# Graph attention: score tiles from scaled float16 pairs of keys and queries, with key buffers of each head's own

### Which function is being tuned?

```python
# x: (4096, 256), adj: (4096, 4096) of 0 and 1, 8 heads, key size 64
adj = jnp.maximum(adjacency_matrix, jnp.eye(n))
keys    = jnp.einsum('nj,hjk->hnk', node_matrix, Wks)
queries = jnp.einsum('nj,hjk->hnk', node_matrix, Wqs)
values  = jnp.einsum('nj,hjk->hnk', node_matrix, Wvs)
atts = jnp.einsum('hqk,hmk->hqm', queries, keys) / key_dim ** 0.5
atts = atts - 1e+16 * (1.0 - adj)[None, :, :]
atts = jax.nn.softmax(atts, axis=-1)
y = jnp.einsum('hqm,hmk,hko->qo', atts, values, Wo)
out = _layernorm(x + y, axis=-1)
```

### What was edited?

Keys and queries are scaled by a bound on their size (the sum of the absolute weights of a head's column times the largest absolute entry of x, a head's largest column), so that each is a pair of float16 values, first and second. A score tile is now the product of the queries' pair with the keys' first part, held twice on the 128 partitions, plus the same with the keys' second part. The scale is undone in the exponential, whose scale becomes a per-head value read from SBUF at a register's address, and in the bias. Both heads' keys have buffers of their own, in four pieces each; a head's pieces are issued between the DMA transposes of a row. The mask's constant goes from 1e16 to 1e28.

```diff
-        self.k_sb = sb("k_sb", [P, N], F32R)
-        self.q_sb = [sb(f"q_sb{h}", [P, G], F32R) for h in range(2)]
-        self.kx_sb = [sb(f"kx_sb{h}", [P, N], BF16) for h in range(2)]
-        self.qx_sb = [sb(f"qx_sb{h}", [P, G], BF16) for h in range(2)]
+        self.s_scale = sb("s_scale", [P, H])
+        self.n_scale = sb("n_scale", [P, H])
+        self.q_sb = [sb(f"q_sb{h}", [P, G], F16) for h in range(2)]
+        self.k_sb = [[sb(f"k_sb{h}{s}", [P, N], F16) for s in range(2)] for h in range(2)]
...
 def load_q
-    sp.dma_start(sh.q_sb[h][own, :].bitcast(F32), q_scr[p, own, cols]).then_inc(sh.qk_in[h], 16)
     for s in range(2):
-        sp.dma_start(sh.qx_sb[h][s * DK:(s + 1) * DK, :], qx_scr[p, s, own, cols]).then_inc(sh.qk_in[h], 16)
+        sp.dma_start(sh.q_sb[h][s * DK:(s + 1) * DK, :], q_scr[p, s, h * DK:(h + 1) * DK, bass.ts(g, QB * P)])\
+            .then_inc(sh.q_in[h], 16)
...
 projections, tensor
+            def sums():
+                pe.wait_ge(ones_set, 1)
+                pe.wait_ge(w_seen, 4)
+                for k in range(2):
+                    for c in range(CD):
+                        nc.tensor.matmul(ps_p[k][:], ones[:], kq_abs[k][:, c, :], start=(c == 0), stop=(c == CD - 1))
...
             for n in range(CHUNKS):
                 turn_x(n)
-            scales()
+                if n == 1:
+                    sums()
+            greatest()
...
 projections, scalar
-                    nc.scalar.activation(high[t % RING][:], ps_p[t % 4][:], ACT.Copy,
-                                         scale=(1.0, -(DK ** -0.5))[t % 2]).then_inc(high_done, 1)
-                    nc.scalar.activation(short[t % RING][:], ps_p[t % 4][:], ACT.Copy,
-                                         scale=(1.0, -(DK ** -0.5))[t % 2]).then_inc(short_done, 1)
+                    nc.scalar.activation(first[t % RING][:], ps_p[t % 4][:], ACT.Copy,
+                                         scale=kq_inv[:, t % 2, t // 2:t // 2 + 1]).then_inc(first_made, 1)
...
 attention, sync
-            def load_cross(p, h):
-                for s in range(2):
-                    sp.dma_start(kx_sb[h][s * DK:(s + 1) * DK, :],
-                                 scr["kx"][p, s, h * DK:(h + 1) * DK, :]).then_inc(qk_in[h], 16)
-
-            def load_k(i, p, chunks):
-                for c in chunks:
-                    sp.wait_ge(scored, RS * i + (RS - S_ROW + c + 1))
-                    sp.sem_inc(sp_held, 1)
-                    sp.dma_start(k_sb[:, c * S_W:(c + 1) * S_W].bitcast(F32), scr["k"][p, :, c * S_W:(c + 1) * S_W])\
-                        .then_inc(k_in[c], 16)
+            def load_k(p, h, n):
+                part, copy = n // 2, n % 2
+                sp.dma_start(k_sb[h][part][copy * DK:(copy + 1) * DK, :],
+                             scr["k"][p, part, h * DK:(h + 1) * DK, :]).then_inc(k_in[h], 16)
...
                 def last_row_loads(n):
+                    if new_v:
+                        load_k(p, 1, n)
...
                 def second_row_loads(n):
+                    if new_k:
+                        load_k(nxt[0], 0, n)
...
                 def third_row_loads(n):
...
-                    if new_k:
-                        load_k(i, nxt[0], (2 * n, 2 * n + 1))
...
 attention, tensor, scores
-                nc.tensor.matmul(ps_s[s % S_RING][:], q_sb[h][:, b * P:(b + 1) * P], k_sb[:, c * S_W:(c + 1) * S_W],
-                                 start=True, stop=False)
-
-                w = S_W // 2
                 for k in range(2):
-                    last = nc.tensor.matmul(ps_s[s % S_RING][:, k * w:(k + 1) * w], qx_sb[h][:, b * P:(b + 1) * P],
-                                            kx_sb[h][:, c * S_W + k * w:c * S_W + (k + 1) * w],
-                                            start=False, stop=(k == 1))
+                    last = nc.tensor.matmul(ps_s[s % S_RING][:], q_sb[h][:, b * P:(b + 1) * P],
+                                            k_sb[h][k][:, c * S_W:(c + 1) * S_W], start=(k == 0), stop=(k == 1))
...
 attention, scalar (exp_f, and exp_t alike)
-                nc.scalar.activation(tile, tile, ACT.Exp, bias=nmax[:, u:u + 1], scale=-1.0,
+                    act.sem_inc(act_held, 1)
+                nc.scalar.activation(tile, tile, ACT.Exp, bias=nmax[:, u:u + 1],
+                                     scale=sh.n_scale[:, bass.ds(2 * (r // GROUPS) + u // QB, 1)],
...
 attention, vector, shifted
-                nc.vector.tensor_scalar(nmax[:, u:u + 1], least[:, u:u + 1], SHIFT, None, ALU.add).then_inc(nmax_ready, 1)
+                nc.vector.tensor_scalar(nmax[:, u:u + 1], least[:, u:u + 1],
+                                        sh.s_scale[:, bass.ds(2 * (r // GROUPS) + u // QB, 1)], SHIFT,
+                                        ALU.mult, ALU.add).then_inc(nmax_ready, 1)
```

More of the change, by code:

```diff
@@ L15 @@
 BANK = 512
-BIG = 1e16
+BIG = 1e28
 EPS = 1e-5
@@ L24 @@
 TINY = 1e-30
+LEAST_BOUND = 0.1
 def due(n):
@@ L46, in __init__ @@
         self.v_scale = sb("v_scale", [P, H])
-        self.k_sb = sb("k_sb", [P, N], F32R)
-        self.q_sb = [sb(f"q_sb{h}", [P, G], F32R) for h in range(2)]
-        self.kx_sb = [sb(f"kx_sb{h}", [P, N], BF16) for h in range(2)]
-        self.qx_sb = [sb(f"qx_sb{h}", [P, G], BF16) for h in range(2)]
+        self.s_scale = sb("s_scale", [P, H])
+        self.n_scale = sb("n_scale", [P, H])
+        self.q_sb = [sb(f"q_sb{h}", [P, G], F16) for h in range(2)]
+        self.k_sb = [[sb(f"k_sb{h}{s}", [P, N], F16) for s in range(2)] for h in range(2)]
         self.stage = [[sb(f"stage{b}{k}", [P, N // PARTS]) for k in range(PARTS)] for b in range(QB)]
         self.mask = [sb(f"mask{b}", [P, N], BF16) for b in range(QB)]
-        self.qk_in = [sem(f"qk_in{h}") for h in range(2)]
-        self.k_in = [sem(f"k_in{c}") for c in range(N // BANK)]
+        self.q_in = [sem(f"q_in{h}") for h in range(2)]
+        self.k_in = [sem(f"k_in{h}") for h in range(2)]
         self.adj_in = [[sem(f"adj_in{b}{k}") for k in range(PARTS)] for b in range(QB)]
@@ L162, in projections @@
         w_abs = sb("w_abs", [P, CD, H, 2, DK])
+        kq_abs = [sb(f"{w}_abs", [P, CD, H * DK]) for w in ("wk", "wq")]
+        kq_sum = sb("kq_sum", [P, 2, H])
+        kq_scale = sb("kq_scale", [P, 2, H])
+        kq_inv = sb("kq_inv", [P, 2, PAIRS])
+        v_sum = sb("v_sum", [P, H])
+        w_sum = sb("w_sum", [P, H * DK])
         w_scale = sb("w_scale", [P, H * DK])
@@ L169, in projections @@
         xT = sb("xT", [P, CD, N])
-        high = [sb(f"high{s}", [P, BANK], F32R) for s in range(RING)]
-        low = [sb(f"low{s}", [P, BANK], BF16) for s in range(RING)]
-        short = [sb(f"short{s}", [P, BANK], BF16) for s in range(RING)]
+        first = [sb(f"first{s}", [P, BANK], F16) for s in range(RING)]
+        second = [sb(f"second{s}", [P, BANK], F16) for s in range(RING)]
         v_f = [sb(f"v_f{u}", [P, H, CB, 2, DK], F16) for u in range(2)]
@@ L191, in projections @@
         sums_made = sem("sums_made")
+        tops_made = sem("tops_made")
+        sums_read = sem("sums_read")
         scaling = sem("scaling")
+        kq_ready = sem("kq_ready")
         wv_scaled = sem("wv_scaled")
         projected = sem("projected")
-        high_done = sem("high_done")
-        low_done = sem("low_done")
-        short_done = sem("short_done")
+        first_made = sem("first_made")
+        second_made = sem("second_made")
         stored = [sem(f"stored{s}") for s in range(RING)]
@@ L204, in stores @@
         def stores(s, tiles):
-            return sum(16 * (5 if t == 0 else 3) for t in range(s, tiles, RING))
+            return sum(16 * (8 if t == 0 else 2) for t in range(s, tiles, RING))
         def turned(n, c):
@@ L245, in _, with store @@
             adj_rows = adj.rearrange("(g b p) n -> g b p n", b=QB, p=P)
-            def store_high(t, n):
-                sp.sem_inc(sp_held, 1)
[L250 to L256, removed]
+            def store(t, part, n, src):
                 sp.sem_inc(sp_held, 1)
@@ L260, in store_cross @@
                 if t == 0:
-                    for hh in range(2):
-                        sp.dma_start(sh.kx_sb[hh][part * DK:(part + 1) * DK, cols],
-                                     src[hh * DK:(hh + 1) * DK, :]).then_inc(stored[t % RING], 16)
+                    for h in range(2):
+                        for copy in range(2):
+                            sp.dma_start(sh.k_sb[h][part][copy * DK:(copy + 1) * DK, cols],
+                                         src[h * DK:(h + 1) * DK, :]).then_inc(stored[t % RING], 16)
                 else:
-                    sp.dma_start((scr["kx"], scr["qx"])[t % 2][t // 2, part, :, cols], src[:])\
+                    sp.dma_start((scr["k"], scr["q"])[t % 2][t // 2, part, :, cols], src[:])\
                         .then_inc(stored[t % RING], 16)
@@ L271, in chunk @@
                     if kind == "qk":
[L272 to L277, removed]
```

(125 more changed lines are left out.)

27 lines of the change are left out of this document (6 added, 21 removed).

### What does the profiler show before the change?

The page is one execution under the profiler, slowest core; times in us unless marked ns, Lnnn a source line. Parts: engine busy times, 40 slices in busy tenths (PEclk is TensorE's granted clock), DMA queues, the critical chain, the costliest instruction groups (busy, mean ns, idle before and its releaser), DMA issues.

```text
span 2951.5 us, 75530 instructions
## 1 busy us (share of the span) xinstructions
PE 2732.1 (93%) x19430; PEld 2084.2 (71%) x19430; DVE 2221.1 (75%) x6348; ACT 2282.1 (77%) x3414; POOL 1427.5 (48%) x946
## 2 busy tenths in 40 slices
PE   7986989898888899999999899999998999999997
PEld 4433767676666677777777677777776777777776
DVE  4335667676766788888888688888887888888885
ACT  2545666676767788888888688888887889889886
POOL 1005666666666444544444354444444455555454
PEclk9998999999999999999999999999999999999999
DMA  4788999999999989888889988888889988788884
GB/s 152 258 292 228 223 229 237 241 239 237 232 238 235 231 185 188 188 184 186 183 180 191 226 183 185 184 182 178 181 182 223 200 174 170 169 181 176 182 173 97
DMA packets 1223364, 590.41 MB, mean 200 GB/s; under 512 B 1105824, under 2 KB 1156000, under 8 KB 1217440
## 3 DMA queue, kind: packets, MB, share of 16 engines
q1 hardware_dynamic: 1207328, 518.71, 80.7%
q0 software_dynamic: 16000, 71.31, 7.8%
HBM read 229.11 MB, written 88.08 MB: 107 GB/s over the span
## 4 chain that ended last, share of the span: by engine, by line
PE 57%; SPq 17%; issue 6%; ACT 4%; DMA 4%; DVE 1%; POOL 0%; ACTq 0%; DVEq 0%; POOLq 0%
SPq L625 13%; PE ps_s L829 12%; PE ps_s L834 11%; PE ps_oy L882 10%; PE ps_t L849 10%; PE ps_oy L867 5%; PE ps_oy L858 5%; PE ps_oy L891 3%; DMA turned<-part 3%; SPq L85 2%; ACT row_f L927 1%; DMA mask<-mask_scr 1%; SPq L76 1%; ACT row_t L931 1%; ACT part L941 1%
## 5 line engine op out<-in xcount | busy, mean ns | idle before, releaser
L726 POOL TENSOR_TENSOR part<-row_f,part 128x1024 f16<-128x1024 f32 x512 | 1095.0, 2143 | 867.0 <-ACT part L941 865.7
L829 PE MATMUL ps_s<-k_sb,q_sb 128*128 128x512 f32 x2048 | 1008.3, 492 | 122.3 <-DVE ext L1012 84.3
L1012 DVE CUSTOM_DVE_ANT_0 row_t<-ps_s,mask 128x512 f32<-128x512 f32 x1024 | 702.9, 687 | 398.8 <-PE ps_s L834 309.9
L927 ACT ACTIVATE row_f<-row_f,nmax 128x1024 f32<-128x1024 f32 x512 | 588.6, 1150 | 396.4 <-DVE nmax L1024 396.2
L882 PE MATMUL ps_oy<-turned,v_sb 128*128 128x256 f16 x4096 | 792.3, 276 | 59.6 <-DMA turned<-part 59.5
L834 PE MATMUL ps_s<-kx_sb,qx_sb 128*128 128x256 bf16 x4096 | 817.6, 282 | 0.0
L1012 DVE CUSTOM_DVE_ANT_0 row_f<-ps_s,mask 128x512 f32<-128x512 f32 x1024 | 683.7, 686 | 171.1 <-PE ps_s L834 75.3
L1032 DVE TENSOR_TENSOR low_w<-ps_t,high_w 128x512 f16<-128x512 f32 x1024 | 702.5, 686 | 10.8 <-ACT high_w L949 8.2
L949 ACT CAST high_w<-ps_t 128x512 f16<-128x512 f32 x1024 | 565.3, 575 | 126.5 <-PE ps_t L849 125.0
L849 PE MATMUL ps_t<-ident,row_t 128*128 128x128 f32 x4096 | 625.7, 276 | 1.9 <-ACT row_t L931 1.8
L829 PEld LDWEIGHTS ps_s<-k_sb,q_sb 128*128 128x128 f32 x2048 | 395.0, 193 | 217.0 <-DVE ext L1012 144.9
(11 more groups left out here) (73 smaller groups left out, 1419.4 us busy)
## 6 DMA issues: line engine op xcount, KB each, us to landing
mask<-mask_scr SPq DMA_DIRECT2D x192, 512.0 KB, 4.4
stage<-in_adj_dram SPq DMA_DIRECT2D x128, 512.0 KB, 5.4
mask_scr<-mask POOLq DMA_DIRECT2D x32, 1024.0 KB, 6.3
turned<-part SPq DMA_TRANSPOSE x1024, 3.9
y_scr<-total POOLq DMA_DIRECT2D x48, 256.0 KB, 6.0
total<-y_scr POOLq DMA_DIRECT2D x48, 256.0 KB, 4.3
q_scr<-high SPq DMA_DIRECT2D x32, 256.0 KB, 2.2
v_scr<-v_f SPq DMA_DIRECT2D x8, 1024.0 KB, 4.2
```

The lines of the kernel that those rows point to most:

```text
L726: nc.gpsimd.tensor_tensor(part[1][u % 2][:, cols], row_f[u % 2][:, cols], part[0][u % 2][:, cols], ALU.subtract).then_inc(second_done, 1)
L829: nc.tensor.matmul(ps_s[s % S_RING][:], q_sb[h][:, b * P:(b + 1) * P], k_sb[:, c * S_W:(c + 1) * S_W], start=True, stop=False)
L927: nc.scalar.activation(tile, tile, ACT.Exp, bias=nmax[:, u:u + 1], scale=-1.0, accum_out=sums[:, u, k:k + 1]).then_inc(f_done, 1)
L1012: nc.vector.tensor_tensor_reduce(row[:, at * S_W:(at + 1) * S_W], ps_s[m % S_RING][:], mask[b][:, c * S_W:(c + 1) * S_W], 1.0, 3e38, ALU.a ...
```

### What were the times without the change?

| | |
|---|---|
| time, median of 3 runs | 2957.67 us (2953.43 to 2970.71) |
| the profiled execution, its own time | 2953.07 us |
| its span in the profile | 2951.5 us |
| granted TensorE clock, mean | 0.973 |
| TensorE matmul (PE) busy | 2732.1 us, 93% |
| TensorE weight loads (PEld) busy | 2084.2 us, 71% |
| VectorE (DVE) busy | 2221.1 us, 75% |
| ScalarE (ACT) busy | 2282.1 us, 77% |
| GpSimd (POOL) busy | 1427.5 us, 48% |
| chain of waits that ended last | PE 57%, SyncE's queue 17%, issue 6%, ACT 4%, DMA 4% |
| of it, SyncE's issue of DMA transposes (L625) | 13% |
| DMA traffic | 590.41 MB, mean 200 GB/s |

### What was predicted before the run?

TensorE was taken to set the pace, with DMA and its issue queue holding the first sixteen rounds. 43 + 8 + 8 - 3 - 2 = 54 us off 2957.7 gave 2904 us, 8 in 10 between 2865 and 2950.

### What happened to the run time?

Run time went up by 1.0%.

The changed kernel took 2985.6 us (median of 10 runs) beside 2954.2 us for the kernel before, run on the same chips: a ratio of 1.0102, with a 95% interval from 1.0078 to 1.0127. It is slower by about 30 us.

The account below looks back on a forecast made before the run.

Parts of the forecast that it names:

- ScalarE gets a scale read through a register in twelve exponentials a round; it has slack, so 2 us: Exponentials on ScalarE: reading the scale through a register was charged 2 us over the whole kernel, as ScalarE had slack.
- TensorE bounded the kernel in most rounds: Middle of the run: TensorE sets the pace, busy 672 of 689 us; the first sixteen rounds were costed apart.
- the score tile falls from 0.46 to 0.44 us: Score tile on TensorE: two float16 products of 512 columns replace one float32r and two bfloat16 products, saving 0.02 to 0.03 us.
- 0.9 us a round: Score tiles on TensorE: 0.02 to 0.03 us saved on each of 32 tiles, about 0.9 us a round.
- 43 and 8 us: Outside the mask stage: 43 us from shorter score tiles over 48 rounds, 8 us from fewer key waits at head-pair changes.
- The first sixteen rounds, forecast at 8 us: Mask stage, held by DMA and its issue queue: query loads with one issue less and half the bytes, 8 us gained.
- 43 + 8 + 8 - 3 = 56 us: Whole kernel without the scale's 2 us: score tiles 43, mask stage 8, key waits 8, less 3 for startup.
- the 8 us for it: Changes of head pair: 13 us of waits for the single key buffer mostly go, a gain of 8 us.
- The startup costs little: Before the first tile: four more products of weight sums and two VectorE passes over the weights cost 3 us.
- The opposing case named in the prediction: ScalarE: register work before each exponential delays DMA transposes, 115 us, ending near 3015 us; slower by over 0.5% given 0.07.

### Why was the prediction wrong?

The main cause: the per-head scale, read from SBUF at a register's address by twelve exponentials and four row shifts a round, costs about 70 us, and it outweighs the 39 us that the rest of the change gains. With constants in place of it the changed kernel took 2914.1 us, with it 2985.6 us; the same operands put alone into the kernel before took it from 2954.2 to 3020.6 us. So 2954.2 - 39 + 70 = 2985.

- The step that failed is the term "ScalarE gets a scale read through a register in twelve exponentials a round; it has slack, so 2 us". It measured about 70 us. Two errors are in it. It priced no operand: even at a fixed address each exponential became 92 to 95 ns longer and each row shift on VectorE 60 ns, and the changed kernel took 2953.3 us so, 39 us above the one with constants. And it took idle time for slack: ScalarE was idle 107 of 689 us in the middle of the kernel before, but 96 of these lay in front of a row's first exponential, behind the row shift that releases it. The register addresses added the other 32 us. In the steady rounds of the changed kernel a waiting first exponential started 0.15 to 0.37 us after the shift instead of 0.03 to 0.15, a semaphore increment on ScalarE included, and the shift started 0.2 us after the row minimum in every other row.
- That TensorE bounded the kernel in most rounds was right for the kernel before, and did not hold for the changed one. Just below it was a second loop, whose length was never worked out: row shift, exponentials and casts on ScalarE, the low float16 part on VectorE, row minimum, next shift. It binds every other row. In the kernel before such a row took 8.83 us, in the changed kernel with constants 8.79 us, with the operands at a fixed address 9.13 us and as changed 9.4 to 9.6 us.
- That the score tile falls from 0.46 to 0.44 us was right: it takes 0.43 us. From it 0.9 us a round was forecast; a steady round fell 0.6 us without the scale operands (38.7 to 38.1). Nearly all of that came in the rows between, 10.3 instead of 10.56 us, because the second loop was already the longest in the others, where VectorE waited for ScalarE's cast. The forecast's own 0.02 us times 32 tiles is 0.64 us; it had taken the upper end of its 0.02 to 0.03.
- From the end of the sixteenth round to the last, the kernel with constants was 21 us shorter in its profiled execution (1886.0 against 1907.1 us), where 43 and 8 us were forecast. The first sixteen rounds, forecast at 8 us, were 21 us shorter from the end of the first to the end of the sixteenth (692.8 against 713.7 us). Single executions decide little there, since the changed kernel and its other variants took 709 to 722 us for the same stretch. Why that stage gained more is open. So part of the 39 us measured, where 43 + 8 + 8 - 3 = 56 us were forecast for all but the scale, came from a stage that was given little: two misses that offset each other.
- The waits for keys fell as forecast, from 13.0 to 2.6 us, but the 8 us for it did not come. With constants the three rounds around a change of head pair took 134.0 and 132.6 us, where they took 131.2 us before. TensorE's waits for DMA transposes there rose from 2.7 to 9.0 and from 3.1 to 9.2 us. The keys' pieces now stand between the transposes in SyncE's order, which would explain it; no run moved them.
- The startup costs little, as forecast: the first score tile came at 237.7 instead of 236.0 us.
- The opposing case named in the prediction had the right place and direction and not the right path. It had register work of 0.1 to 0.2 us delay each of the twelve exponentials, on the way to the DMA transposes, 115 us in all. The register address delayed only the first exponential of a row; what lengthened each was the operand. TensorE's waits for the transposes were 59.5 us in all before and after, and the delay went through the casts and VectorE. Measured for the operands and both registers together it is about 70 us. It was given a chance of 0.07.

### What carries over to other kernels?

When a change takes work off the engine that sets the pace, work out the next loop before counting the gain: follow one item from engine to engine until it releases its own start again, and price everything that the change adds inside. An engine's idle share is not slack if its gaps end on one wait that its own earlier work feeds. How far such a loop is from binding shows in the small waits of the engines it passes, as VectorE's for the cast here. Here a constant that became a value in SBUF cost time on each instruction, 0.09 us on ScalarE and 0.06 us on VectorE, so it pays to apply it where one instruction covers much, or off the loop.

### What did the runs show of the hardware?

- An exponential with its scale as a 128x1 operand took 1242 to 1245 ns for 1024 columns and 2093 to 2095 ns for 2048, against 1149 and 2002 ns with a constant: 92 to 95 ns at either size and at a fixed as at a register's address. The 512-column copies of the projections fit it, 593 to 598 ns before and 688 ns with a scale operand, though their output type changed too.
- On VectorE the row shift took 149 ns on 128x1 with its scalar as a constant and 209 to 210 ns with one from SBUF, and the 512-column subtraction of the projections went from 691 to 751 ns, there with another output type: about 60 ns for a scalar that comes from SBUF.
- With an operand at a register's address (and a semaphore increment before it) a waiting exponential started 0.14 to 0.37 us after its release, where a fixed address or a constant gave 0.03 to 0.15 us. A row shift on VectorE started 0.16 to 0.22 us after the minimum instead of 0.03 to 0.04 us. Behind busy work neither showed a gap.
